# Layer 0's ramp: identity from VectorE, keys and early queries split by ScalarE and TensorE, batch 0's keys moved SBUF to SBUF

### Which function is being tuned?

```python
def _L0_xattn_ref(q, k, v, w_out, b_out):          # 16 heads of width 8
    qh, kh, vh = (split(q), split(k), split(v))    # no projections in layer 0
    scores = jnp.einsum('bhqd,bhkd->bhqk', qh, kh) * scale
    weights = jax.nn.softmax(scores, axis=-1)
    out = jnp.einsum('bhqk,bhkd->bhqd', weights, vh)
    return out.transpose(0, 2, 1, 3).reshape(B, S, E) @ w_out.T + b_out

x = x + _L0_xattn_ref(_layernorm(x), ctx_1024, ctx_1024, w_out, b_out)
x = x + _L0_ffn_ref(_layernorm(x), Wr, W1, W2)              # top-1 of 8 experts
x = x + _L1_xattn_ref(_layernorm(x), ctx_1024, ctx_1024, W_Q, b_Q, W_K, b_K, W_V, b_V, W_O, b_O)
x = x + _L1_ffn_ref(_layernorm(x), w_gate, w_up, w_down)    # quantized
```

### What was edited?

- The identity is built on VectorE (a running count, a transpose of it, a comparison) in place of GpSimd's memset and affine select; the other constants that GpSimd made come from VectorE too.
- Inputs come in smaller first pieces: two tiles of x and two of the context, twice, and then the rest. The ten loads of weights, the biases and a part of the last weights move from the start to step (-1, 2) of ScalarE.
- ScalarE permutes the context (`cperm_act`), in place of VectorE.
- Keys of layer 0 are turned in five pieces of 2, 2, 4, 4 and 4 tiles. A piece's parts are made in its PSUM bank: ScalarE copies it to bf16, TensorE subtracts that by a matmul with the negative identity, and so on, three copies and two matmuls for a piece.
- The queries of the first three batches of each layer are split in the same way, in place of VectorE's three operations.
- Batch 0's keys go from `kp` straight into `kstack`, by 12 DMAs. Batch 1's keys and the later ones go through DRAM as before.
- Zeroing: slot 0 by GpSimd at the start, slot 1 by GpSimd later, slots 2 and 3 by ScalarE at steps (-2, 5) and (-2, 7).

```diff
 # prologue
+            for i, (a, z) in enumerate(((0, 2), (2, 4), (4, 16))):
+                sp.dma_start(ctxt[:, a:z, :], c_v[:, a:z, :]).then_inc(sm("ld_ctx", i), 16)
+            sp.dma_start(x[:, 4:16, :], x_v[:, 4:16, :]).then_inc(sm("ld_x", 2), 16)
+            sp.dma_start(bo[0][:, :], A["L0_xattn_b_out"].partition_broadcast(P)).then_inc(sm("ld_bo"), 16)
+            sp.wait_ge(sm("kzero"), 1)
+            for c in range(3):
+                sp.wait_ge(sm("k_part"), c + 1)
+                direct_keys(sp, 0, c)
+                if c == 0:
+                    direct_keys(sp, 1, c)
+        def direct_keys(eng, r, c):
+            for i in range(SLOTS):
+                if K_SLOT[i] == c:
+                    eng.dma_start(kstack[SROW * i + r:SROW * i + SROW:2, 0, r, :, :], kp[DK * PAIRS * r:DK * PAIRS * (r + 1), c, 0:S]).then_inc(sm("k_first"), 16)
+        def neg_sp(sp):
             sp.wait_ge(sm("neg"), 1)
-            sp.wait_ge(sm("kzero"), 4)
+            sp.wait_ge(sm("kzero"), 2)
+            sp.wait_ge(sm("zeroed"), 4)
...
         def prologue_act(act):
+            act.dma_start(x[:, 0:2, :], x_v[:, 0:2, :]).then_inc(sm("ld_x", 0), 16)
+            act.dma_start(x[:, 2:4, :], x_v[:, 2:4, :]).then_inc(sm("ld_x", 1), 16)
+            cperm_act(act, range(0, 2))
+            act.wait_ge(sm("ident"), 1)
+            C.activation(nidentb[:, :], ident[:, :], ACT.Copy, scale=-1.0).then_inc(sm("ident"), 1)
+            for c in range(3):
+                keys0_part_act(act, 0, c)
+            act.wait_ge(sm("kzero"), 1)
+            for c in (1, 2):
+                act.wait_ge(sm("k_part"), c + 1)
+                direct_keys(act, 1, c)
+            cperm_act(act, range(2, 4))
...
         def prologue_pool(pool):
-            G.memset(ident[:, :], 0.0).then_inc(sm("pool_chain"), 1)
-            G.affine_select(out=ident[:, :], in_=ident[:, :], compare_op=ALU.not_equal, fill=1.0, base=0,
-                            pattern=[[-1, P]], channel_multiplier=1).then_inc(sm("ident"), 1)
-            for i in (2, 3):
-                G.memset(kst_f[:, 2048 * i:2048 * i + 2048], 0.0).then_inc(sm("kzero"), 1)
-            for i in range(2):
-                G.memset(qst_f[:, 2048 * i:2048 * i + 2048], 0.0).then_inc(sm("qzero"), 1)
+            G.memset(kslot(0), 0.0).then_inc(sm("kzero"), 1)
+            G.memset(qslot(0), 0.0).then_inc(sm("qzero"), 1)
+            G.memset(zt[:, :], 0.0).then_inc(sm("zt"), 1)
...
         def prologue_dve(dve):
-            V.memset(neg, -1.0).then_inc(sm("neg"), 1)
-            for i in (0, 1):
-                V.memset(kst_f[:, 2048 * i:2048 * i + 2048], 0.0).then_inc(sm("kzero"), 1)
-            cperm_dve(dve, range(8))
+            dl(V.memset(ones[:, :], 1.0))
+            dl(V.tensor_tensor_scan(count[:, :], ones[:, :], ones[:, :], -1.0, ALU.add, ALU.mult))
+            for k in range(P // BLK):
+                rows = slice(BLK * k, BLK * k + BLK)
+                last = V.transpose(row_of[rows, :], count[rows, rows])
+            dl(last)
+            V.tensor_tensor(ident[:, :], count[:, :], row_of[:, 0:1].to_broadcast([P, P]), ALU.is_equal).then_inc(sm("ident"), 1)
 # a split: queries (keys: keys0_turn_pe, keys0_less_pe, keys0_part_act, on a piece's own bank)
+        def query_parts_act(act, L, n):
+            if n == 2:
+                act.wait_ge(*upto("q_loaded", L, 16 * SLOTS, 0))
+            for c in range(3):
+                if c:
+                    act.wait_ge(sm("q_less"), 2 * n + c + 6 * L)
+                dst = qparts[:, n % 2, c, :]
+                if L == 0:
+                    last = C.copy(dst, misc[:, 0:S])
...
+        def query_less_pe(pe, L, n):
+            for c in range(2):
...
+                T.matmul(misc[:, 0:S], nidentb[:, :], qparts[:, n % 2, c, :], start=False, stop=True, skip_group_check=True).then_inc(sm("q_less"), 1)
 # attention_act, steps of layer 0
+                if L == 0 and (b, s) == (-3, 3):
+                    for i in ACT_SLOTS:
+                        act.wait_ge(sm("parts_ready"), 1)
+                        act.wait_ge(sm("qzero"), 1)
+                        query_slot(act, 0, i)
+                    for c in range(3):
+                        keys0_part_act(act, 1, c)
+                    cperm_act(act, range(4, NT))
+                if L == 0 and late_piece(b, s) is not None:
+                    j, half = late_piece(b, s)
+                    if half == 0 and j > 2:
+                        keys0_part_act(act, j - 1, 2)
+                    if j < len(PIECES):
+                        keys0_part_act(act, j, half)
+                if L == 0 and (b, s) in ((-2, 5), (-2, 7)):
+                    zero_slot_act(act, 2 + s // 7)
+                if L == 0 and (b, s) == (-1, 2):
+                    weights_act(act)
 # attention_pe
                     if s == 0:
+                        if L == 0 and b == 0:
+                            pe.wait_ge(sm("k_part"), 15)
                         pe.wait_ge(*upto("m_loaded", L, 16 * (b // 2 + 1), b % 2))
...
                         if L == 0 and n == 0:
-                            pe.wait_ge(sm("k_first"), 32)
+                            pe.wait_ge(sm("k_first"), 16 * 2 * SLOTS)
...
-                        if u == 2:
-                            pe.wait_ge(sm("d_k", 0) if L == 0 else sm("d_v1"), 4)
+                        if L == 1 and u == 2:
+                            pe.wait_ge(sm("d_v1"), 4)
...
+                    if L == 0 and n < 3:
+                        query_less_pe(pe, L, n)
+                if L == 0 and (b, s) == (-3, 3):
+                    keys0_turn_pe(pe, 1)
+                    keys0_less_pe(pe, 1, 0)
+                    keys0_less_pe(pe, 1, 1)
+                if L == 0 and late_piece(b, s) is not None:
+                    j, half = late_piece(b, s)
+                    if half == 0 and j > 2:
+                        keys0_less_pe(pe, j - 1, 1)
+                    if j < len(PIECES):
+                        if half == 0:
+                            keys0_turn_pe(pe, j)
+                        else:
+                            keys0_less_pe(pe, j, 0)
```

More of the change, by code:

```diff
@@ L80, in emit @@
         identb = sb("identb", [P, P], BF16)
+        nidentb = sb("nidentb", [P, P], BF16)
+        count = sb("count", [P, P])
+        row_of = sb("row_of", [P, BLK])
         ones = sb("ones", [P, P], BF16)
@@ L162, in emit @@
         qst_f = qstack[:, :, :, :].rearrange("p a b c -> p (a b c)").bitcast(F32)
-        kd = [nc.dram_tensor(f"kd{i}", (SROWS, PAIRS, B * S), BF16, kind="Internal").ap() for i in range(2)]
+        kd = [nc.dram_tensor(f"kd{i}", (2, SLOTS * DK, PAIRS, B * S), BF16, kind="Internal").ap() for i in range(2)]
         xs_d = nc.dram_tensor("xs_d", (E8 * REG + P, D), F32, kind="Internal").ap()
@@ L188, in as_perm, with perm_k, as_perm_k, piece_of @@
             return ap.rearrange("a (d r p) -> a d r p", r=2, d=DK)
+        def perm_k(ap):
+            return ap.rearrange("a (p r d) -> a r d p", r=2, d=DK)
+        def as_perm_k(ap):
+            return ap.rearrange("a (r d p) -> a r d p", r=2, d=DK)
         def flat(ap):
             return ap.rearrange("p a b -> p (a b)")
+        PIECES = ((0, 2), (2, 4), (4, 8), (8, 12), (12, 16))
+        piece_bank = (ps[0], ps[1], ps[2], ps[6], ps[0])
+        def piece_of(b):
+            return b if b < 2 else b // 2 + 1
@@ new lines, in piece_tokens, with keys0_turn_pe @@
+        def piece_tokens(j):
+            return slice(P * PIECES[j][0], P * PIECES[j][1]), P * (PIECES[j][1] - PIECES[j][0])
+        def keys0_turn_pe(pe, j):
+            a, z = PIECES[j]
+            pe.wait_ge(sm("cperm"), z)
+            if j == 4:
+                pe.wait_ge(sm("k_part"), 3)
+            for t in range(a, z):
+                last = T.matmul(piece_bank[j][:, P * (t - a):P * (t - a) + P], xn[:, t, :], ident[:, :],
+                                start=(t == a), stop=(t == z - 1), skip_group_check=True)
+            last.then_inc(sm("p_k", 0), 1)
@@ new lines, in keys0_less_pe, with keys0_part_act @@
+        def keys0_less_pe(pe, j, c):
+            cols, n = piece_tokens(j)
+            pe.wait_ge(sm("k_part"), 3 * j + c + 1)
+            T.matmul(piece_bank[j][:, 0:n], nidentb[:, :], kp[:, c, cols], start=False, stop=True, skip_group_check=True).then_inc(sm("k_less"), 1)
+        def keys0_part_act(act, j, c):
+            cols, n = piece_tokens(j)
+            if c == 0:
+                act.wait_ge(sm("p_k", 0), j + 1)
+            else:
+                act.wait_ge(sm("k_less"), 2 * j + c)
+            C.copy(kp[:, c, cols], piece_bank[j][:, 0:n]).then_inc(sm("k_part"), 1)
@@ L194, in keys0_pe @@
         def keys0_pe(pe):
             pe.wait_ge(sm("ident"), 1)
[L196 to L203, removed]
+            keys0_turn_pe(pe, 0)
+            pe.wait_ge(sm("ident"), 2)
+            keys0_less_pe(pe, 0, 0)
@@ L205, in keys1_pe, with late_piece @@
+            keys0_less_pe(pe, 0, 1)
```

(135 more changed lines are left out.)

100 lines of the change are left out of this document (32 added, 68 removed).

### Where does the old version spend its time?

How to read it: one execution, slowest core, us unless ns; L and a number is a source line. 1 busy time by engine, 2 the same in 40 slices (tenths; PEclk the granted TensorE clock), 3 DMA queues, 4 the chain that set the end, 5 groups by cost and what they waited for, 6 DMA issues and landing times.

```text
span 500.4 us, 9468 instructions
## 1 busy us (share of the span) xinstructions
PE 360.4 (72%) x3001; PEld 236.1 (47%) x3001; DVE 378.9 (76%) x1216; ACT 261.1 (52%) x526; POOL 159.3 (32%) x351
## 2 busy tenths in 40 slices
PE   0238999999999548999813889999999815950037
PEld 0112566666665335989701246666665403410037
DVE  7699999999973554574346999999999352789892
ACT  1110477767778126334301067777787712699841
POOL 0832234546553277300073334453432010000000
PEclk9999999999999658999965579999999975985559
DMA  8156343233311012145124113221210000000002
GB/s 220 44 143 236 108 111 96 74 97 108 94 45 60 5 57 61 49 174 191 48 63 107 42 44 79 65 63 52 58 45 2 3 1 0 1 0 0 0 2 84
DMA packets 54175, 34.14 MB, mean 68 GB/s; under 512 B 4950, under 2 KB 51030, under 8 KB 54126
## 3 DMA queue, kind: packets, MB, share of 16 engines
q1 hardware_dynamic: 48862, 29.47, 20.1%
q10 hardware_dynamic: 4240, 1.97, 1.6%
q0 software_dynamic: 1024, 2.10, 1.4%
HBM read 16.26 MB, written 10.49 MB: 53 GB/s over the span
## 4 chain that ended last, share of the span: by engine, by line
PE 47%; DVE 20%; issue 13%; ACT 6%; DMA 5%; POOL 5%; SPq 2%; ACTq 1%; POOLq 0%; DVEq 0%
PE ps L755 10%; PE ps L722 8%; PE ps L742 7%; DVE mx L642 6%; PE ps L995 3%; DMA qstack<-mt 3%; PE ps L1207 3%; PE ps L986 3%; PE ps L1201 3%; DVE am L1116 2%; PE ps L792 2%; DVE kstack L1132 1%; PE ps L780 1%; PE ps L818 1%; PE ps L771 1%
## 5 line engine op out<-in xcount | busy, mean ns | idle before, releaser
L642 DVE TENSOR_REDUCE mx<-ps 128x2 f32<-128x512 f32 x256 | 172.8, 686 | 9.4 <-PE ps L742 9.0
L513 ACT ACTIVATE ex<-ps 128x512 f32<-128x512 f32 x256 | 137.8, 603 | 24.5 <-PE ps L722 23.1
L742 PE MATMUL ps<-kstack,qstack 122*128 122x256 bf16 x512 | 95.3, 302 | 13.1 <-DVE mx L642 8.5
L722 PE MATMUL ps<-qstack,kstack 128*128 128x256 bf16 x512 | 80.9, 279 | 4.7 <-ACT ex L513 3.2
L755 PE MATMUL ps<-ex,vpad 128*32 128x256 f32 x1024 | 68.5, 385 | 0.1
L742 PEld LDWEIGHTS ps<-kstack,qstack 122*128 122x128 bf16 x512 | 45.8, 102 | 45.3 <-DVE mx L642 32.8
L722 PEld LDWEIGHTS ps<-qstack,kstack 128*128 128x128 bf16 x512 | 46.5, 100 | 23.7 <-ACT ex L513 11.6
L1207 PE MATMUL ps<-w3t,kstack 128*128 128x128 f32 x96 | 13.2, 309 | 39.0 <-ACT kstack L1088 39.0
L755 PEld LDWEIGHTS ps<-ex,vpad 128*32 128x32 f32 x1024 | 26.7, 109 | 24.8 <-issue 11.1
L490 POOL TENSOR_SCALAR xn<-x,nw,nmr 128x128 f32<-128x128 f32 x32 | 14.1, 447 | 57.4 <-DVE nmr L604 57.1
L1207 PEld LDWEIGHTS ps<-w3t,kstack 128*128 128x128 f32 x96 | 13.0, 224 | 39.9 <-ACT kstack L1088 39.9
(11 more groups left out here) (189 smaller groups left out, 628.0 us busy)
## 6 DMA issues: line engine op xcount, KB each, us to landing
kstack<-kd SPq DMA_DIRECT2D x32, 192.0 KB, 3.0
qstack<-qparts SPq DMA_DIRECT2D x96, 64.0 KB, 2.6
w<-in_L_ffn_W SPq DMA_DIRECT2D x16, 256.0 KB, 3.1
kd<-c SPq DMA_DIRECT2D x6, 512.0 KB, 2.7
kd<-c SPq DMA_DIRECT2D x6, 384.0 KB, 3.6
ot<-xs_d SPq DMA_DIRECT2D x23, 64.0 KB, 1.8
ys_d<-on SPq DMA_DIRECT2D x23, 64.0 KB, 1.6
ctxt<-in_ctx SPq DMA_DIRECT2D x4, 256.0 KB, 6.3
```

Source lines behind the costliest of these rows:

```text
L513: C.activation(ex[:, n % 4, r, :, :], st_bank[u % 3][:, :].rearrange("p (k q) -> p k q", k=2), ACT.Exp, scale=ISQ).then_inc(sm("exp_done"), 1)
L642: V.reduce_max(mx[:, n % 2, :, r, p], a_bank[u % 3][:, :].rearrange("q (t k) -> q t k", t=2), AX.X).then_inc(sm("red_done"), 1)
L722: last = T.matmul(st_bank[u % 3][:, S * t:S * t + S], kstack[:, b % RING, r, s, P * t:P * t + P], qstack[:, b % RING, s, :], start=(t == 0 ...
L742: last = T.matmul(a_bank[u % 3][:, S * t:S * t + S], qstack[0:MROW, n % RING, p, P * t:P * t + P], kstack[0:MROW, n % RING, r, p, :], star ...
```

### What were the times without the change?

| what | value |
| --- | --- |
| time, median of 3 (lowest to highest) | 501.14 us (500.69 to 501.56) |
| profiled execution, span | 500.4 us |
| TensorE matmul busy | 360.4 us (72%) |
| VectorE busy | 378.9 us (76%) |
| ScalarE busy | 261.1 us (52%) |
| GpSimd busy | 159.3 us (32%) |
| TensorE busy, 0 to 12 us / 12 to 22 / 22 to 30 / 43 to 54 / 64 to 120 | 0.00 / 1.97 / 2.66 / 9.01 / 55.03 us |
| granted TensorE clock, 0 to 64 us | 1.00 |

### What was predicted before the run?

The prediction took the first 54 us to be bound by a string of waits, with ScalarE the new bound there. Exponentials' scores 6 us earlier gave 501.1 - 6 = 495 us, between 487 and 501; faster by over 0.2% at 0.84.

### What happened to the run time?

New time over old: 1.1825, so slower.

The changed kernel takes 592.86 us (591.92 to 595.06), against 501.35 us before (500.69 to 501.88): a ratio of 1.1825, with a 95% interval of 1.1796 to 1.1853. It lost 91.5 us.

What follows compares the result with a forecast made beforehand.

Steps and rivals of the forecast that it cites:

- 501.1 - 6 = 495 us: Whole kernel: first exponential's scores at about 48 us instead of 53.92, 6 us earlier, taken off the end in full.
- Removed are the wait and the 7 us of zeroing ahead of batch 0: Ramp, GpSimd: the 11.62 us wait before the affine select and 7 us of zeroing stacks before batch 0's normalization both go.
- A rival that it named: GpSimd's wait falls before batch 0's normalization, everything behind moves by 10 us, about 505 us; slower given 0.11.
- The identity at 3 us: Start of the ramp: identity matrix estimated ready at 3 us.
- batch 0's keys at 7 us: Ramp: batch 0's keys estimated split at 7 us.
- its queries at 11 us: Ramp: batch 0's queries estimated split at 11 us.
- the first scores at 19 us: Ramp: first scores at about 19 us, after ScalarE splits key piece 1, permutes 12 tiles and splits batch 1's queries.
- ScalarE then becomes the bound, and TensorE's program order ties the scores to it: Ramp: the 24 maxima alone would allow 36 us; ScalarE's list makes it about 48 us for the first exponential's scores.
- the first scores that feed an exponential at 48 us: End of the ramp: these scores at about 48 us because of ScalarE's list, 6 us before the earlier 53.92.
- nine copies, two zeroed slots, the loads: ScalarE before batch 2's query split: copies 0.59 us each, slots some 2.6 us each, 11 loads 5 to 7 us.
- What the ramp gives up comes off the end one for one.: After the ramp: TensorE is nearly full, so the 6 us gained there shortens the total by 6 us.
- Layer 1's queries ... I count as nothing.: Layer 1's query split: three VectorE operations traded for two matmuls and a copy, counted as no time.

### Why was the prediction wrong?

**The main cause was not in the sum.** The prediction was 495 us, and the changed kernel took 592.86 us against 501.35 before. It priced the change as work taken out of the ramp, the stretch ahead of the exponentials, and work given to ScalarE, and summed 501.1 - 6 = 495 us. It had no term for the new row order of the keys that are stored to DRAM; the list of changes ahead of it says that the later keys go through DRAM as before. That order makes each store a DMA whose outermost index has two values. In the changed kernel the six stores of layer 0 then move at 52 GB/s and 12.9% of 16 DMA engines, against 339 GB/s and 89.0% before, and it is 51 us from the first issue to the load behind them (42.1 to 93.0 us). Layer 1's stores stand in front of the expert outputs for some 60 us. With the stored keys in the old order again, and batch 0's direct way kept, the kernel took 501.67 us in place of 592.86; with the new order alone put into the kernel before, it took 599.79 in one run. So the store is the cause, shown from both sides. That it is the outermost index, and not the rows' place in DRAM, is shown by splitting each store into its two halves with rows and bytes unmoved: 511.11 us. Of the 9.4 us that this lies above the old order, 8.6 us are found again as SyncE's longer issuing of twice as many stores; how much of that the end feels, and whether the rows' order has a share, was not separated.

The Trainium skill, on the page "DMA: Bandwidth & Descriptors", section "Rules for kernel authors", says that an outermost dimension smaller than 16 confines a DMA to at most that many of the 16 engines, and advises a multiple of 16 there. The traces agree: 12.9% of 16 engines is 2.1. The same section advises against two transfers to the two halves of the partitions in place of one; here the kernel with the halves took 9.4 us more than the one with a single DMA of 128 rows.

**"Removed are the wait and the 7 us of zeroing ahead of batch 0": the zeroing went, the wait moved.** In the kernel before, GpSimd stands 11.62 us before the affine select that ends the identity matrix. The prediction held this wait to be the affine select's and removed it with the identity. A rival that it named, that the wait belongs to GpSimd's first operation beyond a memset, was nearer. In the kernel before, that operation, the affine select, starts at 12.88 us although it could start at 1.0; in the changed kernel it is batch 0's normalization, ready at 7.1 us, and starts at 13.40. So 6.3 us of the wait stayed in the path, and not the 10 that the rival named, since in both kernels the wait ends at nearly one time, however late it begins. With the normalization moved to VectorE, on top of the old store order, the kernel took 497.72 us in place of 501.67. The identity at 3 us (2.7 measured) and batch 0's keys at 7 us (7.7) were right; its queries at 11 us (17.9) and the first scores at 19 us (28.3) were not.

**"ScalarE then becomes the bound, and TensorE's program order ties the scores to it": the mechanism was right, the size was not.** The prediction put the first scores at 19 us and the first scores that feed an exponential at 48 us. With the old store order the two came at 28.1 and 57.6, and the chain between them ran through ScalarE's copies, its zeroing and its loads up to the split of batch 2's queries at 50.8. So the lateness was there at the first scores already, and the stretch behind them, 29 us in the forecast, took 29.5. That agreement is partly luck: the forecast prices only some 17 of its 29 us (nine copies, two zeroed slots, the loads), and the 11 loads, 5 to 7 us there, took 9.2 us (41.5 to 50.7). In the changed kernel, with its slow stores, the same 11 loads took 6.0 us (41.5 to 47.5). When VectorE normalized batch 0, the first scores came at 23.4 us and the exponentials' at 53.0, so that 4.6 of the 9.6 us came back. The remaining difference was not isolated. While ScalarE issued its loads, TensorE had no matmul from 45 to 50 us and a granted clock of 0.50, where the kernel before had 1.00; what this costs was not separated either.

**"What the ramp gives up comes off the end one for one."** This was not borne out. When batch 0's normalization moved to VectorE, the exponentials started 4.6 us earlier, the first expert matmul 3.3 and the first gather of expert outputs 2.0. The median time fell by 4.0 us, the span of the two profiled executions by 2.2. Against the kernel before, the kernel with the old store order started its exponentials 3.7 us later, but its expert matmuls only 1.6 and its gather 1.2.

**"Layer 1's queries ... I count as nothing."** From the first gather to the end of their profiled executions, the kernel before and the one with only the new row order put into it, which both split layer 1's queries with three VectorE operations, take 249.9 and 250.5 us. The five kernels in which ScalarE and TensorE split those of three batches take 246.4 to 247.6. These 3 us more than make up for the 1.2 us by which the kernel with the old store order is late at the gather, so that the change without its store order comes out even (501.67 against 501.97 us in the same comparison). In that stretch the change has the query split besides the order of the keys, and the order alone gave 250.5 us; the split was not run by itself, so that it is the reason is likely and not shown.

### What carries over to other kernels?

When a diff re-orders an array, read every DMA that touches it again as the instruction will have it. Here an outermost index of two in place of 128 took a store from 339 GB/s to 52, and it showed in the profile as a queue that was always busy at 12.9% of 16 engines. What a slow transfer delays can be another one behind it in its queue, as the expert outputs behind layer 1's keys here, so follow the chain to the issues ahead of the DMA that is named. And before a wait is counted as removed with the instruction that shows it, ask which instruction on that engine would now stand first.

### What did the hardware show that was not expected?

- GpSimd's first operation other than a memset starts between 12.88 and 13.77 us in all seven traces, be it an affine select that was free to start at 1.0 us, a normalization free at 7.1 or a sum whose last input, the bias, landed at about 10.7 (6.7 us after its issue at 4.0); memsets ran on it from 0.3 us. The Trainium skill's page "GPSIMD Engine Reference", section "Instruction dispatch", tells of some 6 us of code loading at the first call of a freshly loaded kernel, with no instruction in the profile; the waits here (11.9, 6.3 and some 2.4 us) end at nearly one time instead. What ends them was not tried.
- Issuing a DMA is not of constant cost. A load of 64 KB (the bias of layer 1's output) took ScalarE 0.45 us to issue in the changed kernel, and 1.46 us in the one with the old store order, where stores and loads kept the DMA engines 83% busy (42.2 to 52.0 us, 294 GB/s). Busy engines alone are not the reason: in the kernel before, ScalarE issued the same load in 0.45 us between 4.6 and 9.5 us, with the engines busy throughout at 287 GB/s. What makes an issue long was not tried. A store with an outermost index of two cost SyncE 7.4 to 8.2 us from the third one on, as long as it took to move 384 KB at 52 GB/s (7.6 us).
- In the changed kernel TensorE had no matmul from 60 to 97 us, and its granted clock was 0.50, the lower of its two levels (1.2 GHz); it was 1.00 (2.4 GHz) again from 105 us on, when the exponentials had begun and TensorE was full. In the kernel before with the row order alone, TensorE had no matmul from 70 to 97 us either, and its granted clock stayed at 1.00; the first four score matmuls behind the gap took 1.04 us there and 1.01 in the changed kernel. So the waits do not settle the clock: over the span it was 0.792 in the one and 0.857 in the other, at about the same time. What made the difference was not tried. In the changed kernel the first groups of eight expert matmuls after a gap took 1.71 us, later ones 0.89.
